# Expert weights earlier and by six powers, gatings and squares ahead of the Newton rounds, scores in four row tiles

**Trace summary.** The page is one execution under the profiler, slowest core; times in us unless marked ns, Lnnn a source line. Parts: engine busy times, 40 slices in busy tenths (PEclk is TensorE's granted clock), DMA queues, the critical chain, the costliest instruction groups (busy, mean ns, idle before and its releaser), DMA issues.

```text
span 931.9 us, 14502 instructions
## 1 busy us (share of the span) xinstructions
PE 800.4 (86%) x4800; PEld 655.1 (70%) x4800; DVE 595.1 (64%) x1691; ACT 573.0 (61%) x890; POOL 559.7 (60%) x605
## 2 busy tenths in 40 slices
PE   1846456989898999989999989899998999989998
PEld 1635345777787877877777778787786877768887
DVE  2479674867776767768586777676776858543221
ACT  1455665767768675767666776767576766543221
POOL 2448486766668585858676666858585867633010
PEclk9867777999999999999999999999999999999999
DMA  8200001020110201020102010020102010101010
GB/s 255 95 7 12 7 12 46 1 71 7 28 41 13 64 12 58 12 62 14 59 1 70 8 36 34 13 64 12 58 12 62 4 58 1 58 1 58 1 57 11
DMA packets 37355, 34.84 MB, mean 37 GB/s; under 512 B 23153, under 2 KB 34078, under 8 KB 35230
## 3 DMA queue, kind: packets, MB, share of 16 engines
q1 hardware_dynamic: 34934, 28.88, 11.1%
q0 software_dynamic: 1248, 4.73, 1.5%
q10 hardware_dynamic: 1096, 0.29, 0.2%
HBM read 28.30 MB, written 4.33 MB: 35 GB/s over the span
## 4 chain that ended last, share of the span: by engine, by line
PE 43%; POOL 17%; DVE 16%; issue 11%; ACT 9%; DMA 4%; ACTq 0%; POOLq 0%; DVEq 0%
PE h_ps L807 13%; PE y_ps L820 12%; POOL over L335 8%; PE m_ps L771 5%; POOL sw L417 4%; ACT signs L526 4%; PE s_ps L762 4%; PE m_ps L780 3%; DVE g L1072 3%; DMA sw_all<-sw_scratch 3%; DVE fsum L948 3%; PE m_ps L715 2%; DVE fold_a L945 2%; ACT over L528 2%; ACT hid L577 2%
## 5 line engine op out<-in xcount | busy, mean ns | idle before, releaser
L335 POOL TENSOR_TENSOR over<-S,tau 128x1232 f32<-128x1232 f32 x128 | 286.9, 2253 | 227.8 <-DVE tau L966 225.3
L820 PE MATMUL y_ps<-w_sb,hid 128*128 128x256 f32 x1152 | 280.4, 387 | 29.3 <-ACT hid L577 29.3
L807 PE MATMUL h_ps<-x1nT,w_sb 128*128 128x256 f32 x1152 | 277.5, 384 | 0.0
L820 PEld LDWEIGHTS y_ps<-w_sb,hid 128*128 128x128 f32 x1152 | 212.6, 191 | 72.6 <-ACT hid L577 44.6
L807 PEld LDWEIGHTS h_ps<-x1nT,w_sb 128*128 128x128 f32 x1152 | 216.7, 192 | 31.0 <-issue 3.0
L528 ACT ACTIVATE over<-over 128x1232 f32<-128x1232 f32 x128 | 155.5, 1228 | 3.0
L948 DVE TENSOR_REDUCE fsum<-over 128x16 f32<-128x1232 f32 x96 | 137.2, 1429 | 18.7 <-ACT over L528 18.5
L1072 DVE SCALAR_TENSOR_TENSOR g<-h_ps,sw_all 128x512 f32<-128x512 f32 x128 | 87.6, 685 | 81.2 <-DMA sw_all<-sw_scratch 43.7
L577 ACT ACTIVATE hid<-g 128x512 f32<-128x512 f32 x144 | 89.7, 623 | 64.7 <-DVE g L1072 64.2
L526 ACT ACTIVATE signs<-over 128x1232 bf16<-128x1232 f32 x96 | 117.3, 1222 | 3.6 <-POOL over L335 3.5
L922 DVE MAX8 top<-S 128x8 f32<-128x77 f32 x512 | 74.7, 223 | 12.4 <-ACT S L516 12.4
(11 more groups left out here) (103 smaller groups left out, 935.0 us busy)
## 6 DMA issues: line engine op xcount, KB each, us to landing
sw_all<-sw_scratch SPq DMA_DIRECT2D x16, 1024.0 KB, 5.3
x_sb<-in_x SPq DMA_DIRECT2D x16, 256.0 KB, 2.7
w_sb<-in_w POOLq DMA_DIRECT2D x2, 2048.0 KB, 12.1
out_y<-wk_sb SPq DMA_DIRECT2D x16, 256.0 KB, 5.6
sw_all<-in_ctx SPq DMA_DIRECT2D x1, 1078.0 KB
v_block<-v_all SPq DMA_DIRECT2D x56, 9.6 KB
wk_sb<-in_wk SPq DMA_DIRECT2D x1, 256.0 KB
wv_sb<-in_wv SPq DMA_DIRECT2D x1, 256.0 KB
```

What stands on the lines that cost most here:

```text
L335: return pool.tensor_tensor(dst, S[:, p, t], tau[:, p, t].rearrange("p (h o) -> p h o", o=1).broadcast_to([P, NH, NK]), ALU.subtract)
L807: last = pe.matmul(h_ps[:, i % 2, c, :], w1_sb[:, e, k, c * P:(c + 1) * P], x1nT[:, p, k, :], start=(k == 0), stop=(k == KC - 1))
L820: last = pe.matmul(y_ps[:, t, :], hid[:, i % 2, c, t * P:(t + 1) * P], w2_sb[:, e, c, :], start=(i == 0 and t == 0 and c == 0), stop=(i == ...
```

**Starting point.**

| | before |
|---|---|
| time, median of three runs | 932.8 us (932.24 to 937.07) |
| the profiled execution: time, span | 933.74 us, 931.9 us |
| TensorE matmul busy | 800.4 us (86%) |
| VectorE busy | 595.1 us (64%) |
| ScalarE busy | 573.0 us (61%) |
| GpSimd busy | 559.7 us (60%) |
| mean granted clock | 0.956 |
| between 434 and 485 us, about one steady turn: TensorE, VectorE, ScalarE, GpSimd busy | 47.31, 36.40, 35.67, 35.36 us of 51 |
| chain that ended last, by engine | PE 43%, POOL 17%, DVE 16%, issue 11%, ACT 9%, DMA 4% |

**Task.**

```python
x = x + xattn(layernorm(x), ctx, ctx)      # scores = q k^T / 4 per head, attn = sparsemax(scores)
n = layernorm(x)
logits = n @ gate_w.T
idx = top_k(logits + lb_bias, 2)
w = sigmoid(logits[idx]); w = w / (sum(w) + 1e-6)
hidden = square(relu(n @ w1[e].T))         # for every expert e, H = 256
moe = sum over e of w[e] * (hidden @ w2[e].T)
x = x + moe + square(relu(n @ cfc.T)) @ cproj.T
```

**Change tried.** The routing weights: before, both choices were added, the eight shares normalised, and 16 values per partition raised to the power 0.5. Now the two chosen sigmoids and their regularised sum are reduced out, six values are raised to 0.5 or -0.5, multiplied, and spread over the eight experts. On GpSimd this whole block and the check of the thresholds now stand ahead of the last subtraction of round 1. On ScalarE the copy of the transposed weights stands ahead of the last sign and relu of round 1, and squares 2 and 5 stand ahead of the second sign and relu of their rounds. On VectorE gatings 2, 5 and 6 stand ahead of the Newton round or the norm that they stood inside or behind, and the final sum of the old sequence moves into the gap of round 1 of the next turn. The scores become eight matmuls of 32 rows and 154 columns, four of them on distinct row groups, the fourth group writing a bank of m_ps; the key copy has two heads per 32 rows, and heads lie in their natural order. The core of the diff:

```diff
@@ -27,9 +27,10 @@
 SPARE = 18
 BANK = 512
 SB = 3
-HALF = P // 2
-GH = HALF // DH
-PLACES = (0, 1, 2, 3, 14, 15, 4, 5, 6, 7, 12, 13, 8, 9, 10, 11)
+ROWS = 32
+RT = P // ROWS
+GH = ROWS // DH
+HALF_KEYS = GH * NK
 FLAT = NH * NK
 CHUNKS = -(-FLAT // P)
 LAST = FLAT - (CHUNKS - 1) * P
@@ -96,7 +97,7 @@
         head_of = sb("head_of", [P, GH])
         iota = sb("iota", [P, E])
         ones = sb("ones", [P, 1])
-        half_pow, neg_half_pow = sb("half_pow", [P, T * E]), sb("neg_half_pow", [P, T])
+        neg_half_pow = sb("neg_half_pow", [P, T])
         x_sb = sb("x_sb", [P, 2, T, D])
@@ -137,9 +138,10 @@
         biased, best = sb("biased", [P, T, E]), sb("best", [P, T, 8])
         best_at, best_f = sb("best_at", [P, T, 8], U32), sb("best_f", [P, T, 2])
         apart = sb("apart", [P, T, 2, E])
-        chosen = sb("chosen", [P, T, E])
-        sigm, wsel = sb("sigm", [P, T, E]), sb("wsel", [P, T, E + 1])
-        wsum, wrec, wnorm = sb("wsum", [P, T]), sb("wrec", [P, T]), sb("wnorm", [P, T, E])
+        picked = sb("picked", [P, T, 2 * E + 1])
+        roots, exponents = sb("roots", [P, T * 2 + T]), sb("exponents", [P, T * 2 + T])
+        shares, spread = sb("shares", [P, T, 2]), sb("spread", [P, T, 2, E])
+        sigm = sb("sigm", [P, T, E])
         sw = sb("sw", [P, T, E])
         swT = sb("swT", [E, TOK])
         sw_all = sb("sw_all", [P, 2, E, TOK])
...
@@ -266,7 +268,7 @@
                 for c, s, lo, hi in PIECES:
                     sp.dma_start(v_block[lo - c * P:hi - c * P, ring:ring + 2, BLOCKS.index((c, s // 2)),
                                          s % 2 * DH:(s % 2 + 1) * DH],
-                                 v_all[lo - s * NK:hi - s * NK, 2 * i:2 * i + 2, PLACES[s] * DH:(PLACES[s] + 1) * DH]
+                                 v_all[lo - s * NK:hi - s * NK, 2 * i:2 * i + 2, s * DH:(s + 1) * DH]
                                  ).then_inc(v_placed[i % 2], 16)
             def turn(b, p, q, new=False, late=False, old=False):
...
@@ -395,10 +398,10 @@
                 apart_all = apart[:].rearrange("p t j e -> p (t j e)")
                 pool.tensor_scalar(apart_all, apart_all, 0.0, None, ALU.is_equal).then_inc(pick_chain.sem, 1)
                 pool.wait_ge(pick_chain.sem, pick_chain.at(m, 3))
-                pool.tensor_tensor(chosen[:], apart[:, :, 0], apart[:, :, 1], ALU.add).then_inc(pick_chain.sem, 1)
-                pool.wait_ge(pick_chain.sem, pick_chain.at(m, 4))
                 pool.wait_ge(logits_sigm.sem, logits_sigm.at(m))
-                pool.tensor_tensor(wsel[:, :, 0:E], sigm[:], chosen[:], ALU.mult).then_inc(pick_chain.sem, 1)
+                pool.tensor_tensor(picked[:, :, 0:2 * E].rearrange("p t (j e) -> p t j e", j=2), apart[:],
+                                   sigm[:].rearrange("p t (o e) -> p t o e", o=1).broadcast_to([P, T, 2, E]),
+                                   ALU.mult).then_inc(pick_chain.sem, 1)
             def late_rstd(m):
                 pool.wait_ge(f_veps_ready.sem, f_veps_ready.at(m))
@@ -409,13 +412,18 @@
             def late_weight_roots(m):
                 pool.wait_ge(w_chain.sem, w_chain.at(m))
-                pool.tensor_tensor(wnorm[:], wsel[:, :, 0:E],
-                                   wrec[:].rearrange("p (t o) -> p t o", o=1).broadcast_to([P, T, E]),
-                                   ALU.mult).then_inc(w_ready.sem, 1)
-                pool.wait_ge(w_ready.sem, w_ready.at(m))
+                pool.tensor_tensor(roots[:], roots[:], exponents[:], ALU.pow).then_inc(root_chain.sem, 1)
+                pool.wait_ge(root_chain.sem, root_chain.at(m, 1))
+                pool.tensor_tensor(shares[:], roots[:, 0:2 * T].rearrange("p (t j) -> p t j", t=T),
+                                   roots[:, 2 * T:].rearrange("p (t o) -> p t o", o=1).broadcast_to([P, T, 2]),
+                                   ALU.mult).then_inc(root_chain.sem, 1)
+                pool.wait_ge(root_chain.sem, root_chain.at(m, 2))
+                pool.tensor_tensor(spread[:], apart[:],
+                                   shares[:].rearrange("p t (j o) -> p t j o", o=1).broadcast_to([P, T, 2, E]),
+                                   ALU.mult).then_inc(root_chain.sem, 1)
+                pool.wait_ge(root_chain.sem, root_chain.at(m, 3))
                 pool.wait_ge(swT_done.sem, swT_done.at(m - 1))
-                pool.tensor_tensor(sw[:].rearrange("p t e -> p (t e)"), wnorm[:].rearrange("p t e -> p (t e)"),
-                                   half_pow[:], ALU.pow).then_inc(sw_ready.sem, 1)
+                pool.tensor_tensor(sw[:], spread[:, :, 0], spread[:, :, 1], ALU.add).then_inc(sw_ready.sem, 1)
             def turn(b, p, q, new=False, mid=False, late=False, old=False, ahead=True):
                 if new:
@@ -442,12 +450,12 @@
                     subtract(b, p, 1, 0)
                 if late:
                     late_pick(b - 2)
+                if mid:
+                    mid_verdict(b - 1)
+                if late:
+                    late_weight_roots(b - 2)
                 if new:
                     subtract(b, p, 1, 1)
-                if mid:
-                    mid_verdict(b - 1)
-                if late:
-                    late_weight_roots(b - 2)
             turns(pool, turn, lambda: new_rstd(0))
@@ -510,11 +518,11 @@
             def new_scores(b, p, t):
                 act.wait_ge(s_done.sem, s_done.at(b, t + 1))
                 act.wait_ge(attn_checked.sem, attn_checked.at(b - 2))
-                flat = S[:, p, t].rearrange("p h k -> p (h k)")
-                act.activation(flat[:, 0:12 * NK].rearrange("p (a n) -> p a n", a=2), s_ps[:, 0:2, 0:6 * NK],
+                slots = S[:, p, t].rearrange("p (c r j) k -> p r c (j k)", c=KC, j=GH)
+                act.activation(slots[:, 0:SB], s_ps[:, :, 0:KC * HALF_KEYS].rearrange("p r (c n) -> p r c n", c=KC),
                                ACT.Copy, scale=DH ** -0.5)
-                act.activation(flat[:, 12 * NK:], s_ps[:, 2, 0:4 * NK], ACT.Copy, scale=DH ** -0.5
-                               ).then_inc(s_taken.sem, 1)
+                act.activation(slots[:, SB], m_ps[:, 0, 0:KC * HALF_KEYS].rearrange("p (c n) -> p c n", c=KC),
+                               ACT.Copy, scale=DH ** -0.5).then_inc(s_taken.sem, 1)
             def sign_relu(b, p, r, t):
                 act.wait_ge(over_ready.sem, over_ready.at(b, rt(r, t)))
...
@@ -602,10 +610,11 @@
                 square(1)
                 if mid:
                     sign_relu(b - 1, q, 2, 0)
+                square(2)
+                if mid:
                     sign_relu(b - 1, q, 2, 1)
                 if new:
                     new_scores(b, p, 0)
-                square(2)
                 if new:
                     new_scores(b, p, 1)
                 if b == 0:
@@ -624,9 +633,10 @@
                 if new:
                     sign_relu(b, p, 0, 0)
                     keys_on(1)
+                square(5)
+                if new:
                     sign_relu(b, p, 0, 1)
                     keys_on(2)
-                square(5)
                 if late:
                     late_norm(b - 2, p)
                 if late:
@@ -645,10 +655,10 @@
                 if new:
                     sign_relu(b, p, 1, 0)
                 square(8)
+                if late:
+                    late_roots(b - 2)
                 if new:
                     sign_relu(b, p, 1, 1)
-                if late:
-                    late_roots(b - 2)
             turns(act, turn, lambda: new_norm(0, 0))
@@ -724,16 +734,12 @@
                 else:
                     pe.wait_ge(aT_taken.sem, aT_taken.at(b - 3))
-                for c, r, h0, n, bank, col in ((0, 0, 0, 4, 0, 0), (0, 1, 0, 4, 1, 0), (1, 0, 0, 4, 2, 0),
-                                               (1, 1, 2, 2, 0, 4), (1, 1, 0, 2, 1, 4)):
-                    rows = slice(r * HALF, (r + 1) * HALF)
-                    if (c, bank) == (1, 0):
-                        pe.wait_ge(s_front.sem, s_front.at(b, t + 1))
-                    last = pe.matmul(s_ps[:, bank, col * NK:(col + n) * NK], qT[rows, c, t * P:(t + 1) * P],
-                                     k_diag[rows, c, h0:h0 + n, :].rearrange("p h k -> p (h k)"),
-                                     start=True, stop=True)
-                    if (c, bank) == (0, 0):
-                        last.then_inc(s_front.sem, 1)
+                for c in range(KC):
+                    for r in range(RT):
+                        rows = slice(r * ROWS, (r + 1) * ROWS)
+                        bank = s_ps[:, r] if r < SB else m_ps[:, 0]
+                        last = pe.matmul(bank[:, c * HALF_KEYS:(c + 1) * HALF_KEYS], qT[rows, c, t * P:(t + 1) * P],
+                                         k_diag[rows, c].rearrange("p h k -> p (h k)"), start=True, stop=True)
                 last.then_inc(s_done.sem, 1)
             def late_unsettled(m):
...
@@ -924,7 +929,7 @@
```

(63 more changed lines are left out.)

**Forecast.** The prediction took TensorE as nearly full in a steady turn of 50.3 us. A net 1.0 us for each of 16 turns, and a little from the drain, gave 916 us, with 892 to 942 us for 8 times in 10.

**Outcome.** Faster: a run takes 1.5% less time than it did.

The changed kernel takes 919.35 us (median of four runs, 916.0 to 922.12) where the kernel before takes 933.29 us: a ratio of 0.9846, with an interval of 0.9812 to 0.988. The forecast was 916 us, so the sum came out. The reasons behind it did not, as the turns show.

A forecast was written before the change was run, and what follows sets the result against it.

The forecast's parts named there:

- 16 turns at 1.0 us: Whole kernel: each of 16 turns was to shorten by 1.0 us, the low end of a net 1.0 to 1.5 us.
- a little at the end: Drain at the end of the kernel: a small further gain, given no size of its own.
- The wait of 1.7 us per turn for the roots: TensorE in a steady turn: its wait for the routing roots, 20.0 us in about twelve turns, should go.
- the estimate of 1.4 us for six powers: Routing roots on GpSimd: 1.4 us for six values, on the line between 2.93 us for 16 and 0.72 for 2.
- nearly full: TensorE in a steady turn of 50.3 us: reordering could give at most about 3.4 us per turn.
- gave back half of the gain: Newton loop through GpSimd, ScalarE and VectorE: little slack, so half is given back, leaving net 1.0 to 1.5 us per turn.
- The first Newton round (round 0) behind gating 6: Start of the Newton rounds: round 0 may end a microsecond later, yet the roots' wait of 1.7 us should go.
- Half of the squares' wait: TensorE in a steady turn: gatings and squares ahead of the rounds take perhaps half of 1.8 us per turn.
- The scores count as nothing: Scores on TensorE, 1.60 us per tile before: four row groups could run side by side, but no gain was counted.
- serial weight loads: Scores on TensorE: 16 records with a weight load each would need about 2.1 us per tile if serial.
- The way to the slower side: Late last subtraction plus serial loads (0.5 us per tile): turn about 0.8 us longer, 946 us; chance of slower 0.23.
- late last subtraction: Last subtraction of round 1, starting over 2 us later: might delay the next turn's round 1 beyond the roots' gain.

**Why the time was right and the reasons were not.**

**The main cause.** The earlier, cheaper routing roots made the kernel faster. With them alone the kernel before, 933.3 us, takes 923.4 us (ratio 0.9899); the changed kernel with the old roots put back takes 954.0 us (ratio 1.0219). How this is shared among the six powers, the earlier place on GpSimd and the earlier copy on ScalarE was not taken apart. Nothing else in the change gains by itself: the scores alone give 943.5 us, the order alone 953.9 us. With the new roots in place the order does gain: roots and order together take 918.2 us, and the scores added to them give 919.4 us.

**Where it gains.** The forecast counted 16 turns at 1.0 us and a little at the end. That step failed. A steady turn takes 50.27 us after 50.37 us before, so eleven of them gain 1.0 us and not 11. The gain lies where the pipeline fills and drains, 9.75 us up to turn 4 and 5.44 us from turn 15 on, places that the forecast had as a little at the end or not at all. That the total came out at 919.4 us beside a forecast of 916 us is luck. At the end of turn 2 no expert network is running yet that could cover the roots, and TensorE waits for them once, here between 90 and 200 us, before and after:

```profile
PE m_ps L665 <- POOL sw L417: 9.2, 1, 9.2
```

```profile
PE m_ps L675 <- POOL sw L426: 5.5, 1, 5.5
```

All four kernels with the old roots show one wait of 9.2 us there and all four with the new ones 5.5 us. Turns 2 and 3 together take 101.2 to 103.8 us with the old roots and 96.9 to 98.4 us with the new; between kernels that differ in the roots alone, 3.9 to 6.6 us come from there. Turns 0 and 1 also differ by 3.8 us between the two traces, but turn 0 takes 26.67 us in the changed kernel and 29.05 us in the same kernel with gating 6 put back, which has the same instructions in that turn, so these are not credited to the change. The last turns gain 5.4 us, by the order: it gives 2.2 us there without the new roots and 5.5 us with them (both with the old scores), and the roots alone give nothing there. TensorE at the drain before (timeline):

```profile
805.59 0.55 PE L665 MATMUL m_ps<-ident,sw 128*8 128x128 f32 x2 [2.33 <-POOL sw L417]
805.93 3.45 PE L807 MATMUL h_ps<-x1nT,w_sb 128*128 128x256 f32 x8
...
822.47 3.55 PE L820 MATMUL y_ps<-w_sb,hid 128*128 128x256 f32 x8 [4.08 <-ACT hid L577]
```

and after:

```profile
799.30 1.97 PE L825 MATMUL y_ps<-w_sb,hid 128*128 128x256 f32 x8 [1.67 <-DVE unsettled_count L993]
...
813.42 1.99 PE L825 MATMUL y_ps<-w_sb,hid 128*128 128x256 f32 x8 [0.73 <-ACT hid L585]
```

Before, each of the two waits cost itself and then a layer at the lower clock, about 3.5 us in place of 2.0: the mean granted clock is 0.54 from 805.90 to 809.40 us and 0.55 from 822.40 to 826.10 us. After, square 2 comes without waiting for the Newton round, the waits are short, and the mean granted clock from 793.84 to 837.84 us is 1.00.

**The wait of 1.7 us per turn for the roots would go.** It did: 20.0 us in twelve turns became nothing, and the estimate of 1.4 us for six powers met 1.35. But a wait that goes is not time that is won. TensorE's waits in those twelve turns rose from 43.1 to 59.8 us, while the turn stayed. The forecast took TensorE for nearly full. It named the Newton loop through GpSimd, ScalarE and VectorE as what opposes and gave back half of the gain for it; nearly all of it went back. A ring through GpSimd, ScalarE, VectorE and TensorE sets the turn, and the roots were one of two nearly equal ways around a part of it. With the roots alone changed, the turn fell by 0.48 us in the fastest run, and TensorE waited 1.2 us per turn for VectorE to take a count that stands inside round 1, which now ends later because its last subtraction starts behind the roots.

**The first Newton round (round 0) behind gating 6, in which VectorE multiplies a hidden layer by the roots, would end a microsecond later.** This was seen, and its size was about right, but it was set against the roots' wait alone and is not in the sum. VectorE waits 1.43 us for that gating in each turn. With gating 6 back inside the round the changed kernel takes 908.3 us and a turn 49.42 us: 0.85 us per turn were lost there, nearly all of the 0.95 us that the rest of the change wins in a steady turn.

**Half of the squares' wait would go.** The wait fell from 21.1 to 12.4 us. What that is worth in time was not isolated: no run moved the squares or the other gatings alone.

**The scores count as nothing.** Right in the sum (918.2 us with the old scores in the changed kernel, 919.4 us with the new; without the new roots and order the new scores cost 10 us), wrong in the price. The forecast feared serial weight loads, 2.1 us per tile. The tile took 0.73 us in place of about 1.6, and gained 0.79 us on the chain of a turn. This came back as 0.9 us in a fold on VectorE, which now starts while GpSimd adds the residual and takes 1.40 us in place of 0.48. The Trainium skill, SBUF — State Buffer, section "Who interferes with whom", says that a VectorE instruction with two SBUF inputs contends with a GpSimd instruction that reads SBUF, that the ports they share are an exclusive lock, and that the order of issue decides who blocks. By that rule the fold, which starts 0.25 us behind the residual, should end about one undisturbed fold of 0.48 us after it, and the trace nearly agrees: the residual ends at 430.48 us, the fold at 430.83. But a fold that starts at 438.61 us, inside the 1.35 us of the power of six values on GpSimd, takes 0.48 us, so not every GpSimd instruction holds a fold up.

**The way to the slower side** joined the late last subtraction and serial loads. The subtraction is on the ring now, as feared; the loads are not serial.

**What to carry to other kernels.**

When several engines pass work round in a fixed order, a wait on the busiest engine tells where the ring is held, not what it is worth: cut the chain of one turn at the same instructions before and after, and see which piece gives back. Price the fill and the drain apart from the steady turns, since there one wait is paid in full and may be paid again in a lower TensorE clock. Before an instruction is moved ahead of a round, look up when its own input is ready in the trace, and build the parts of a joint change alone: here one part won, two lost alone, and one placement within the last cost about 10 us.

**What was not expected of the hardware.**

- Four row groups work side by side, loads included: 16 records of 32 rows and 154 columns took 0.73 us, where 10 records of 64 rows took 1.6 us. The Trainium skill, TensorE: Matmul & The Clock Gate, section "Part 3: Packing small matmuls — row/col tiling", says that weight loads overlap running matmuls when their row groups differ; the trace agrees, where the first matmuls are recorded from 452.75 to 453.16 us and further loads from 452.85 us on. Loads run beside one another too: three together span 0.19 us from 452.74 us, and the fourth, of 0.18 us, begins at 452.76 us.
- A power on GpSimd costs by the element of the free axis: 0.72 us for 2, 1.35 us for 6, 2.93 us for 16, about 0.16 us for each more.
- A 0.48 us fold on VectorE took 1.40 us beside one GpSimd instruction of 1.30 us, and 2.08 us beside a subtraction of 2.25 us; both ended 0.35 us after it. Beside GpSimd's power of six values it took 0.48 us.
- Shortening TensorE's work alone made its clock fall in some turns: with the shorter scores alone, two waits of about 1 us came close together, and in one turn the layer behind them took 3.37 us at a granted clock of 0.57. That turn's mean fell from 1.00 to 0.97, and it was 1.6 us longer. In the turn before, the same two waits were followed by a layer of 1.99 us at 1.00, so the waits alone do not foretell it.
